# A two-layer Mamba and expert kernel: the expert tiles move into the mixer's loop, and GpSimd makes one group of four of the drive

**Profile.** How to read it: one execution, slowest core, us unless ns; L and a number is a source line. 1 busy time by engine, 2 the same in 40 slices (tenths; PEclk the granted TensorE clock), 3 DMA queues, 4 the chain that set the end, 5 groups by cost and what they waited for, 6 DMA issues and landing times. The chain is left out here.

```text
span 3472.1 us, 41341 instructions
## 1 busy us (share of the span) xinstructions
PE 2536.1 (73%) x12806; PEld 1874.5 (54%) x12807; DVE 2882.7 (83%) x3553; ACT 1536.7 (44%) x2751; POOL 1713.8 (49%) x893
## 2 busy tenths in 40 slices
PE   4889899898986566675775766666766756658994
PEld 3666666666663344544544544444544445447993
DVE  6888898888872799999999999999999999942222
ACT  3444444444431555545555454455455554421110
POOL 3333333333322576666667766766766777630003
PEclk9999999999998776786785886877867867668997
DMA  2000000000004211111111111011111111123113
GB/s 95 4 5 5 5 3 5 5 5 5 5 5 143 75 37 36 38 34 37 36 36 37 36 35 37 34 35 38 36 36 35 34 36 37 40 101 133 36 35 110
DMA packets 94347, 133.57 MB, mean 38 GB/s; under 512 B 12688, under 2 KB 56336, under 8 KB 94256
## 3 DMA queue, kind: packets, MB, share of 16 engines
q1 hardware_dynamic: 80688, 107.38, 10.1%
q10 hardware_dynamic: 10496, 16.78, 1.4%
q0 software_dynamic: 3072, 8.39, 0.8%
HBM read 107.61 MB, written 23.33 MB: 38 GB/s over the span
## 5 line engine op out<-in xcount | busy, mean ns | idle before, releaser
L1275 DVE TENSOR_TENSOR_SCAN m_H<-m_bank,m_carry,m_H 128x512 f32<-128x512 f32 x1024 | 1229.4, 1256 | 24.9 <-ACT m_bank L1173 24.7
L1345 POOL TENSOR_TENSOR m_H<-m_H,m_Csb 128x2048 f32<-128x2048 f32 x256 | 1158.2, 4524 | 24.4 <-POOL m_carry L1342 8.2
L1173 ACT ACTIVATE m_bank<-m_delta,m_A 128x512 f32<-128x512 f32 x1024 | 704.1, 691 | 873.3 <-DVE m_H L1275 870.0
L1032 PE MATMUL m_bank<-r_ident,m_H 128*128 128x128 f32 x4096 | 719.3, 350 | 262.8 <-POOL m_H L1345 224.7
L1032 PEld LDWEIGHTS m_bank<-r_ident,m_H 128*128 128x128 f32 x4096 | 650.8, 185 | 404.7 <-POOL m_H L1345 285.9
L1266 DVE TENSOR_TENSOR m_H<-m_bank,m_du 128x2048 f32<-128x2048 f32 x256 | 578.8, 2261 | 22.2 <-POOL m_du L1334 9.3
L1342 POOL TENSOR_TENSOR m_carry<-m_H,r_ones 128x4 f32<-128x4 f32 x256 | 80.8, 316 | 589.6 <-DVE m_H L1275 589.5
L1024 PE MATMUL m_bank<-m_stack,m_pick 96*128 96x512 bf16 x256 | 119.9, 468 | 301.6 <-DVE m_H L1266 295.0
L642 DVE SCALAR_TENSOR_TENSOR cv<-f_xp,f_conv_w,cv 128x128 f32<-128x128 f32 x576 | 250.0, 500 | 1.1
L1024 PEld LDWEIGHTS m_bank<-m_stack,m_pick 96*128 96x128 bf16 x256 | 26.6, 104 | 359.7 <-DVE m_H L1266 348.2
L1685 POOL DMA_INDIRECT e_back<-slot_y,s_slot_i x32 | 31.4, 982 | 359.2 <-PEq L1677 349.7
(11 more groups left out here) (258 smaller groups left out, 4289.7 us busy)
## 6 DMA issues: line engine op xcount, KB each, us to landing
m_Csb<-c_rows SPq DMA_DIRECT2D x256, 256.0 KB, 3.2
e_w<-in_w ACTq DMA_DIRECT2D x16, 1024.0 KB, 13.6
slot_x<-t_zeros SPq DMA_DIRECT2D x1, 4992.0 KB, 16.9
r_xT<-slot_x SPq DMA_DIRECT2D x39, 128.0 KB, 2.0
slot_y<-r_xT SPq DMA_DIRECT2D x39, 128.0 KB, 1.7
r_x<-in_u SPq DMA_DIRECT2D x1, 4096.0 KB, 15.4
normed<-xn SPq DMA_DIRECT2D x32, 128.0 KB, 1.7
m_H<-normed SPq DMA_DIRECT2D x32, 128.0 KB, 2.1
```

What stands on the lines that cost most here:

```text
L1032: mm = nc.tensor.matmul(b[j][:, g * P:(g + 1) * P], H[:, s % WORK, g, j * P:(j + 1) * P], R["ident"][:, :], start=(s == 0 and g == 0), sto ...
L1173: nc.scalar.activation(b[5 + g % 2][:, :], delta[:, br, g, :], ACT.Exp, scale=A[:, br, g, n:n + 1]).then_inc(sem["dA"], 1)
L1275: nc.vector.tensor_tensor_scan(h, b[5 + g % 2][:, :], h, carry[:, s, g:g + 1], ALU.mult, ALU.add).then_inc(sem["scan"], 1)
L1345: nc.gpsimd.tensor_tensor(H[:, s % WORK, :, :], H[:, s % WORK, :, :], repeat(Csb[:, s % CRING, :], GI), ALU.mult).then_inc(sem["P"], 1)
```

**Old kernel.**

| what | value |
|---|---|
| median of the runs | 3472.43 us |
| the profiled execution: time, span | 3473.8 us, 3472.1 us |
| mean granted TensorE clock, as a share of full speed | 0.824 |
| busy, share of the span: PE, DVE, ACT, POOL | 73%, 83%, 44%, 49% |
| 1240 to 3010 us (inside the mixer, 1770 us): busy PE, DVE, ACT, POOL | 1184.42, 1731.23, 914.23, 1209.08 us |
| the same stretch: granted clock, DMA rate | 0.75, 36 GB/s |
| 3060 to 3390 us (mostly experts): busy PE, DVE, ACT, POOL | 281.02, 85.52, 49.36, 13.66 us |
| the same stretch: granted clock, DMA rate | 0.90, 79 GB/s |

**Reference program.**

```python
# mixer, for both branches (16 states each), 512 channels d
dA  = exp(delta * A)                    # per channel and state
dBu = (delta * u) * B                   # B: one row of 4096 tokens per state
h   = dA_t * h + dBu_t                  # recurrence over the tokens
y   = sum over states of h * C + D * u  # y1 - y2, then y * silu(z), then out_proj
# experts: each row goes to the one expert that its router picks
y = gelu(x @ W1[e]) @ W2[e]             # W1: 256 x 1024, W2: 1024 x 256, f32
out = mask * y * max_prob
```

**Patch.** The stage of the experts is gone. Their 39 tiles run inside the mixer's loop, five per mixer tile, at fixed steps; each loads its own expert's W1 and W2 (1 MB each) from DRAM, by DMAs that ScalarE issues after reading the expert's number. They share PSUM bank 7 with the mixer's projections, ScalarE does all their copies and two Gelus, and W1, W2 and the tile's data lie where the transposed x was; this goes to DRAM and comes back 512 columns at a time. The rows of B are stored to DRAM beside those of C and read back repeated over the partitions, and GpSimd multiplies the fourth channel group with them; VectorE's drive covers three. VectorE no longer copies anything for the experts. The gather at the end is unchanged.

```diff
@@ second_mixer: the drive
-                nc.vector.tensor_tensor(H[:, s % WORK, :, :], repeat(b[4][:, :], GI), du[:, br, :, :], ALU.mult).then_inc(sem["dBu"], 1)
+                nc.vector.tensor_tensor(H[:, s % WORK, 0:GD, :], repeat(b[4][:, :], GD), du[:, br, 0:GD, :], ALU.mult).then_inc(sem["dBu"], 1)
...
                     dve.wait_ge(sem["dA"], GI * S + g + 1)
+                    if g == GD:
+                        dve.wait_ge(sem["dBp"], S + 1)
...
+            def drive(t, s):                       # GpSimd
+                S, br = t * SPT + s, s // NS
+                pool.wait_ge(sem[f"b{s % BRING}"], 16 * (t * (SPT // BRING) + s // BRING + 1))
+                pool.wait_ge(sem["du"], 2 * t + br + 1)
+                wait(pool, sem["acc"], S - WORK + 1)
+                nc.gpsimd.tensor_tensor(H[:, s % WORK, GD, :], Bsb[:, s % BRING, :], du[:, br, GD, :], ALU.mult).then_inc(sem["dBp"], 1)
...
                 for s in range(SPT):
                     product(l, s)
+                    if s + 2 < SPT:
+                        drive(l, s + 2)
+                    elif has_next(l):
+                        drive(l + 1, s + 2 - SPT)
@@ SyncE: rows of B, slot tiles, the columns of xT
+            def load_b(t, s):
+                wait(sp, sem["dBp"], t * SPT + s - BRING + 1)
+                sp.dma_start(Bsb[:, s % BRING, :], bc_row(t, s)).then_inc(sem[f"b{s % BRING}"], 16)
+            def load_slots(m):
+                wait(sp, sem["ex_turned_ps"], m)
+                sp.dma_start(xs, slot_rows(S["slot_x"], m)).then_inc(sem["ex_x"], 16)
@@ TensorE: one expert tile (turn, raise in two halves, lower in two halves)
+            def raise_slots(m, half):
...
+                for j in range(GE // 2):
+                    f = half * (GE // 2) + j
+                    for k in range(KM):
+                        mm = nc.tensor.matmul(b[7][:, j * P:(j + 1) * P], w1[:, k * FE + f * P:k * FE + (f + 1) * P], xsT[:, k * P:(k + 1) * P],
+                                              start=(k == 0), stop=(k == KM - 1))
+                mm.then_inc(sem["ex_up_ps"], 1)
+            def lower_slots(m, half):
...
+                for f in range(GE):
+                    mm = nc.tensor.matmul(b[7][:, 0:P], hT[:, f * P:(f + 1) * P], w2[:, f * DM + half * P:f * DM + (half + 1) * P], start=(f == 0), stop=(f == GE - 1))
+                mm.then_inc(sem["ex_down_ps"], 1)
@@ ScalarE
+            def load_w(m, w, dst, view):
+                cell = T["tile_expert"][0:1, m:m + 1] if isinstance(m, int) else T["tile_expert"][0:1, bass.ds(m, 1)]
+                e = act.value_load(cell, min_val=0, max_val=NE - 1)
+                act.dma_start(dst, D[w][bass.ds(e, 1), :, :].rearrange("a (k p) n -> p (a k) n", p=P)).then_inc(sem["ex_" + w], 16)
+            def take_raw(m):
+                act.wait_ge(sem["ex_up_ps"], 2 * m + 1)
+                wait(act, sem["ex_down_ps"], 2 * m)
+                nc.scalar.activation(hT[:, 0:FH], b[7][:, :], ACT.Copy).then_inc(sem["ex_raw"], 1)
+            def gelus(m, more):
+                act.wait_ge(sem["ex_raw"], m + 1)
+                act.wait_ge(sem["ex_up_ps"], 2 * m + 2)
+                nc.scalar.activation(hT[:, FH:FE], b[7][:, :], ACT.Gelu)
+                nc.scalar.activation(hT[:, 0:FH], hT[:, 0:FH], ACT.Gelu).then_inc(sem["ex_gelu"], 1)
+                nc.scalar.preload_act_table_set("natural_log_exp_and_others")
+                if more:
+                    load_w1(m + 1)
+            def take_down(m, half, more=True):
+                act.wait_ge(sem["ex_down_ps"], 2 * m + half + 1)
+                if not half:
+                    wait(act, sem["ex_stored"], 16 * m)
+                nc.scalar.activation(o[:, half * P:(half + 1) * P], b[7][:, 0:P], ACT.Copy).then_inc(sem["ex_out"], 1)
+                if half and more:
+                    load_w2(m + 1)
...
                     exps(l, s, 2)
                     exps(l, s, 3)
+                    if s == 0:
+                        take_turned(m)
+                    if s == 2:
+                        take_raw(m)
...
+                    if s == 7:
+                        gelus(m, True)
+                    if s in (8, 9):
+                        take_down(m, s - 8)
...
+                    if s == 14:
+                        gelus(m + 1, True)
...
+                    if s == 19:
+                        gelus(m + 2, True)
...
+                    if s == 27:
+                        gelus(m + 3, has_next(l))
...
+                    if s == 31 and has_next(l):
+                        gelus(m + 4, True)
@@ assign_slots, SyncE
             load_mixer_weights(sp, W, D, sem["mixer_loaded"])
+            for t in range(NL):
+                sp.dma_start(S["xT"].rearrange("(k p) n -> p k n", p=P)[:, :, t * LT:(t + 1) * LT], R["xT"][:, :, t * LT:(t + 1) * LT]).then_inc(sem["xT_kept"], 16)
@@ build
-        experts(nc, R, D, S, T)
+        gather_outputs(nc, R, S, T)
```

More of the change, by code:

```diff
@@ L812 @@
 CLEAD = CRING - 1
+BRING = 2
+GD = GI - 1
 LB = LT // P
+PER = 5
 MIXER_LOADS = 10
@@ L862, in second_mixer, with carve, slot_rows @@
         LAST = NL - 1
+        xt = R["xT"][:, :, 0:LT]
+        def carve(k, first, n):
+            return R["xT"][:, k, LT + first:LT + first + n]
+        w1, hT = carve(0, 0, KM * FE), carve(0, KM * FE, FE)
+        xs, xsT = carve(0, KM * FE + FE, DM), carve(0, KM * FE + FE + DM, DM)
+        w2, o = carve(1, 0, GE * DM), carve(1, GE * DM, DM)
+        Bsb = carve(1, GE * DM + DM, BRING * LT).rearrange("p (a n) -> p a n", a=BRING)
+        FH = FE // 2
+        def slot_rows(dram, m):
+            return dram[m * P:(m + 1) * P, :] if isinstance(m, int) else dram[bass.ds(m * P, P), :]
         def row_ring(t):
@@ L872, in tiles, with is_last @@
             tile(LAST)
+        def is_last(t):
+            return isinstance(t, int) and t == LAST
         def is_first(t):
@@ L908, in _, with bc_row @@
-            store_c(0)
+                rows = S["bc_rows"][t * 2 * SPT:(t + 1) * 2 * SPT, :] if isinstance(t, int) else S["bc_rows"][bass.ds(t * 2 * SPT, 2 * SPT), :]
+                sp.dma_start(rows, low[LOW:3 * LOW, :]).then_inc(sem["bc_stored"], 16)
+            def bc_row(t, first):
+                row = t * 2 * SPT + first
+                return (S["bc_rows"][row:row + 1, :] if isinstance(t, int) else S["bc_rows"][bass.ds(row, 1), :]).to_broadcast([P, LT])
+            def load_c(t, s):
+                wait(sp, sem["P"], t * SPT + s - CRING + 1)
+                sp.dma_start(Csb[:, s % CRING, :], bc_row(t, SPT + s)).then_inc(sem[f"c{s % CRING}"], 16)
@@ L911, in _ @@
             stack_up(0, 1)
-            sp.wait_ge(sem["c_stored"], 16)
+            sp.wait_ge(sem["bc_stored"], 16)
+            for s in range(BRING):
+                load_b(0, s)
             for s in range(CLEAD):
                 load_c(0, s)
+            for q in range(RING):
+                sp.wait_ge(sem[f"scattered{q}"], 16 * (NT // RING))
+            load_slots(0)
             def tile(l):
                 for s in range(SPT):
+                    if s == 0 and has_next(l):
+                        load_xt(l, False)
+                    if s == 8:
+                        load_xt(l, True)
+                    if s == 2:
+                        if has_last(l):
+                            put_slots(PER * l - 1)
+                        load_slots(PER * l + 1)
+                    if s == 11:
+                        put_slots(PER * l)
+                    if s == 12:
+                        load_slots(PER * l + 2)
+                    if s == 18:
+                        put_slots(PER * l + 1)
+                    if s == 19:
+                        load_slots(PER * l + 3)
+                    if s == 22 and has_next(l):
+                        load_slots(PER * l + 4)
+                    if s == 26:
+                        put_slots(PER * l + 2)
+                    if s == 30:
+                        put_slots(PER * l + 3)
+                    if s == 31 and has_next(l):
+                        load_slots(PER * (l + 1))
                     if s == 24 and has_next(l):
-                        store_c(l + 1)
+                        store_bc(l + 1)
                         sp.wait_ge(sem["lo"], l + 2)
                         stack_up(l + 1, 0, range(BC_THIRDS - 1))
-                        sp.wait_ge(sem["c_stored"], 16 * (l + 2))
+                        sp.wait_ge(sem["bc_stored"], 16 * (l + 2))
                         stack_up(l + 1, 0, range(BC_THIRDS - 1, BC_THIRDS))
@@ L980, in project_dt @@
                 if br:
-                    wait(pe, sem["z_in"], GI * t)
+                    pe.wait_ge(sem["ex_raw"], PER * t + 1)
                     wait(pe, sem["dt_abs"], GI * (2 * t + br) + g)
@@ L1077, in tile @@
                         skip(l)
+                    if s == 0 and has_last(l):
+                        lower_slots(m - 1, 0)
+                    if s == 8 and has_last(l):
```

(62 more changed lines are left out.)

302 lines of the change are left out of this document (166 added, 136 removed).

**Predicted.** VectorE was taken to set the mixer's pace, busy 1731 of 1770 us. The sum 3472 - 324 - 143 + 86 + 40 + 5 = 3136 us gave a forecast of 3140 us, 8 times in 10 between 3070 and 3230 us.

**Effect.** New time over old: 0.911, so faster.

The changed kernel takes 3161.85 us (median of 4 runs, 3161.06 to 3167.44), against 3471.3 us for the kernel before: a ratio of 0.911, with a 95% interval of 0.9095 to 0.9126. That is 309 us less; the forecast was 3140 us, 332 us less. The profiled execution has a span of 3159.3 us, 312.8 us less than before.

The account below looks back on a forecast made before the run.

Parts of the forecast that it names:

- The experts' own stage: Between weight loads at 3101.4 us and first gather at 3425.6 us: 324 us wholly on the path, to be saved.
- way to end slower: Mixer: TensorE and ScalarE, sharing one bank, wait at every hand-over; tiles hold scans over 12 us; chance of slower 0.02.
- The drive: VectorE's drive in the mixer shrinks from 2048 to 1536 columns, 0.56 us in each of 256 steps: 143 us less.
- ScalarE's Gelu blocks: ScalarE in the mixer: a 4.9 us block has 2.7 us of room, overruns by 2.2 us, 39 times: 86 us more.
- TensorE's work for the experts: TensorE's mixer steps where expert halves meet convolution and projections run longer than 6.7 us: 40 us more in all.
- GpSimd stays under VectorE's pace: Mixer: GpSimd takes 512 drive columns, some 1.15 us; its step of about 6.2 us stays under VectorE's 6.7: no cost.
- Storing xT first: Storing xT first adds about 5 us.

**Why the prediction came near, and which of its steps missed.**

The forecast was 3140 us, the kernel took 3161.85 us, inside the range of 3070 to 3230 us. The main cause of the gain is the one it named. The experts' own stage left the path: between the last scan and the first gather lie 29.5 us instead of 354.6, and these 325.1 us less stand against a forecast of 324. What the move costs inside the mixer is measured by the kernel with the experts moved and the drive left whole on VectorE: it took 3200.47 us, 271 us less than before, and its mixer was 51 us longer. The forecast's way to end slower, each of the 39 expert tiles holding the scans up for over 12 us, did not come: VectorE's idle time in the mixer rose by 128 us, 3.3 us a tile.

**The drive, 143 us forecast.** GpSimd multiplies one channel group of four in VectorE's place. VectorE's instruction shrank as forecast, from 2261 to 1733 ns, which over 256 steps is 135 us. With GpSimd's quarter of the drive moved and the experts left in their own stage the kernel took 3342.70 us, 129 us less. But beside the experts it is worth only 39 us, 3200.47 against 3161.85. The forecast kept the gain whole and allowed for the shorter step only in the Gelu blocks; but the shorter the step of VectorE, the less room there is for everything that the other engines must finish within it. VectorE's idle time in the mixer is 41 us before, 40 with the drive alone, 86 with the experts alone, and 170 with both.

**ScalarE's Gelu blocks, 86 us forecast.** This step missed. A Gelu block is ScalarE's two table loads and two Gelus for one expert tile; the forecast took it as 4.9 us and its overrun as a loss of 2.2 us, 39 times. The block takes 3.7 us, since the read of the expert's number and the DMA issue run while the table load and the Gelus do. And with the Gelus made copies and their table loads gone, the kernel took 3151.08 us: 11 us less, not 86.

**TensorE's work for the experts, 40 us forecast.** The forecast put 40 us on the steps where expert pieces meet convolution and projections. No run confirms it as a cost of the experts' matmuls: with half of them left out the kernel took 3164.02 us, no less. But the clock fell from 0.90 to 0.84 with them, and each convolution piece took 4.05 instead of 3.67 us, so their price at an unchanged clock stays open. The forecast left the clock out. It rose from 0.75 in the mixer before to 0.90 after, so that the 4096 matmuls that add up the products took 587 us of TensorE instead of 719. TensorE was 74% busy instead of 67%.

**GpSimd stays under VectorE's pace, no cost forecast.** This step missed. The forecast set GpSimd's step of 6.2 us against 6.7 us of VectorE. GpSimd's is 6.1 us (a product 4.53, a quarter of the drive 1.30, the carry 0.31), but VectorE's scans and drive overlap a little and take only 6.4 us a step, and GpSimd was 84% busy in the mixer. After its products of delta and u (2.36 us each, in two steps that follow each other) it falls behind, and the product that follows ends 7.4 us after its last scan, against 4.9 us without the drive. TensorE adds it up in order, ahead of a convolution piece, and ScalarE waits for du itself. With three quarters of that du work left out the kernel took 3139.91 us, 22 us less. With the drive moved but no experts in the loop the same lag, 7.0 us there, costs nothing that shows: idle time did not rise.

**Storing xT first, 5 us forecast.** The first scan starts at 1159.5 us, before at 1159.4 us: no cost.

**What was missing.** First, the loop through the one shared PSUM bank. ScalarE copies an expert piece out only after the fourth exp of a step, then the whole convolution piece runs (3.7 us), and ScalarE waits for it between the second and the third exp of the next step. With half of the convolution's taps and of the low-rank projection left out the kernel took 3132.17 us, 30 us less, though this took 60 us from TensorE's pieces and halving the experts' matmuls, which gave nothing, took 139 us (at a clock of 0.89 here and 0.84 there). Moving only the place of ScalarE's copies by one exp gave 3149.71 us, 12 us less. Second, ScalarE's back edge, the branch to the start of its loop: its sequencer stood 6.1 to 6.8 us after the branch at each of five edges, 0.2 us before the change. ScalarE written out in a straight line took 24 us of idle time at step 0 away, but the kernel took 3158.00 us, not to be told from 3161.85. In that trace GpSimd waited 62 us for the rows of B instead of 36.5, behind SyncE's own back edge of 4 to 5 us; whether that edge alone took the gain was not tried.

The costs that were forecast sum to 131 us (86 + 40 + 5). Those measured sum to 147 us, the 135 us of the drive and the 12 us by which the mixer grew. The total came near because it was about as large, not because its terms were right: that was luck. The main cause of these costs is that VectorE waits for ScalarE's exps, 160 us in the changed kernel and 25 us before; what holds the exps up is only in part shown. Of the some 90 us that are lost between the two parts, up to 22 us go with GpSimd's lag. The 30 us of the mixer's pieces belong in part to the experts alone, where step 19 already waits 11.6 us. The rest is spread over steps that each lose some 0.5 us or more of waiting, as much as the 0.53 us that the drive gains in a step (steps 3, 8, 24, 26, 28), and which limit each of them meets was not tried. Nor was the experts' traffic taken away in any run: 1 MB of W1 and of W2 for each tile, 123 GB/s in the mixer instead of 36. In the trace no wait of TensorE is put down to these weights, so a cost would have to lie in what else the traffic slows, such as the rows of B.

**What to carry to other kernels.**

Two changes that both lean on the slack around one engine don't add: price the second against the step that the first leaves, with every chain that must close within it (here exp, expert copy, convolution, copy, exp in a step of 6.4 us), and not against the idle share. In an in-order queue the place of a piece can count for more than its length: taking 17 us of expert pieces from TensorE in each of eight mixer tiles gave nothing, taking 7 us from each at the place where ScalarE waits gave 30 us in all. The first also lowered TensorE's clock and made the pieces at that place 0.4 us longer, so look at the clock too before such a test is read. When a wait is removed and the time stays, look for the next one at the same place before giving up the mechanism.

**What the runs showed of the hardware.**

Some loops have slow back edges, and two that grew got them. From the branch to the next instruction of the sequencer ScalarE took 0.2 us with 346 instructions in the loop and 6.1 to 6.8 us with 484; SyncE 0.2 us with 236 (the drive alone) and 4.0 to 5.3 us with 282 (as counted in the traces). VectorE's took 3.3 to 3.7 us with 408 before the change already and 2.7 to 2.8 us with 440 after it; GpSimd's 0.2 us with 223; TensorE's 0.1 us, with over 1500 records in its loop before and over 2200 after. So the length of the loop alone does not tell. At each of ScalarE's five slow edges the profile has instruction DMAs, the last of them landing 0.2 to 0.7 us before the sequencer goes on, and over the whole kernel the instruction queues moved 2.42 MB instead of 1.03 MB. By the Trainium skill, page "Runtime: NRT & Kernel Launch", section "Instruction fetch mechanics", a taken branch whose target lies outside the two pages of instructions that an engine holds has to fetch the page first. The stall and the instruction DMAs in it agree with that, at 4 to 7 us an edge for ScalarE and SyncE; where the loops lie among the pages no run here shows.

TensorE's mean granted clock, as a share of full speed, moved with its work. In 1240 to 2900 us it was 0.75 before, 0.79 with the drive alone, 0.87 with the experts alone, 0.90 with both, and 0.84 with half of the experts' matmuls left out. So work added to a partly idle TensorE cost less than its length (the same 4096 matmuls fell from 719 to 587 us), and work taken away returned less (139 us of expert pieces gone, 70 us less busy).

ScalarE's register load of the expert's number (0.28 us) and its DMA issue (0.39 us) ran during the table load and the Gelus; the block of two table loads and two Gelus took 3.7 us, no more than these four (2 x 1.28 + 0.60 + 0.62 us).
